# Two-layer gated block with a 64-expert layer: the order of the expert pairs on TensorE

**Profile.** One profiled execution on the slowest core, in us unless ns is written; L12 is line 12 of the kernel. 1 busy time (PEld: TensorE's weight loads), 2 busy tenths in 40 slices (PEclk: granted clock), 3 DMA queues, 4 the chain that ended last, 5 costly groups with the idle time before them and its releaser, 6 DMA issues.

```text
span 1116.7 us, 16206 instructions
## 1 busy us (share of the span) xinstructions
PE 1012.3 (91%) x6118; PEld 583.7 (52%) x6118; DVE 583.5 (52%) x1212; ACT 321.0 (29%) x463; POOL 484.4 (43%) x471
## 2 busy tenths in 40 slices
PE   7988889999999999999999886789999999997686
PEld 6975544554464554555544532337656655653232
DVE  3332553765856756757658534641544443443466
ACT  3421024124133322232240241331433333332121
POOL 1100023625756666637557286054245555445100
PEclk9998999999999999999999997899999999999799
DMA  8882079489490671652503132426879999983898
GB/s 308 299 330 94 32 270 369 181 332 336 174 342 3 211 302 43 250 219 95 192 1 115 78 123 108 188 117 256 285 296 407 375 377 356 376 323 151 321 415 342
DMA packets 93640, 262.27 MB, mean 235 GB/s; under 512 B 10470, under 2 KB 10598, under 8 KB 92800
## 3 DMA queue, kind: packets, MB, share of 16 engines
q1 hardware_dynamic: 43776, 146.18, 35.3%
q10 hardware_dynamic: 31872, 63.97, 15.2%
q0 software_dynamic: 17920, 51.15, 11.6%
HBM read 129.91 MB, written 139.72 MB: 241 GB/s over the span
## 4 chain that ended last, share of the span: by engine, by line
PE 72%; DMA 11%; DVE 8%; ACT 3%; issue 3%; another core or an unknown queue 1%; POOL 1%; SPq 0%; POOLq 0%; ACTq 0%; DVEq 0%
PE banks L1186 17%; PE banks L1194 11%; PE banks L1728 8%; PE banks L1287 6%; DMA e_eo<-y_d 5%; PE banks L1327 5%; PE banks L1738 4%; DVE t_nmx L1000 4%; PE banks L1345 4%; PE banks L1714 4%; DMA wdnT<-in_wud 3%; ACT t_probs L799 2%; PE banks L1208 2%; DMA wmix<-in_wud 2%; DMA wo<-in_wud 2%
## 5 line engine op out<-in xcount | busy, mean ns | idle before, releaser
L1564 POOL DMA_INDIRECT y_d<-e_eo,e_ids x128 | 125.1, 977 | 142.1 <-DVE e_eo L1652 109.1
L1000 DVE TENSOR_REDUCE t_nmx<-banks 128x4 f32<-128x2048 f32 x64 | 146.4, 2288 | 64.9 <-PE banks L1287 64.9
L708 POOL TENSOR_TENSOR t_psum<-t_psum,t_probs 128x512 f32<-128x512 f32 x112 | 138.5, 1269 | 72.8 <-ACT t_probs L799 70.7
L799 ACT ACTIVATE t_probs<-banks 128x2048 f32<-128x2048 f32 x56 | 105.2, 1878 | 127.7 <-PE banks L1330 97.1
L720 POOL DMA_INDIRECT xs_d<-r_norm,r_xaddr x96 | 96.7, 1007 | 45.6 <-issue 25.4
L1287 PE MATMUL banks<-b_key,b_qry 32*128 32x512 f32 x512 | 76.4, 667 | 27.4 <-DVE t_nmx L1000 18.7
L1327 PE MATMUL banks<-b_qry,b_key 32*128 32x512 f32 x512 | 73.7, 645 | 17.5 <-ACT t_probs L799 10.3
L708 POOL TENSOR_TENSOR t_psum<-t_probs,t_probs 128x512 f32<-128x512 f32 x56 | 72.0, 1321 | 26.5 <-ACT t_probs L799 19.2
L678 POOL TENSOR_TENSOR f_rstd<-f_veps,mhalf 128x2 f32<-128x2 f32 x24 | 17.0, 707 | 141.7 <-DVE f_veps L900 141.7
L1646 DVE TENSOR_TENSOR e_hT<-banks,e_gate 128x256 f32<-128x256 f32 x32 | 13.6, 425 | 120.2 <-PE banks L1738 64.8
L1186 PE MATMUL banks<-wmix,f_normT 128*128 128x256 f32 (+1 forms) x256 | 65.9, 409 | 3.9 <-issue 3.2
(11 more groups left out here) (211 smaller groups left out, 1559.8 us busy)
## 6 DMA issues: line engine op xcount, KB each, us to landing
xs_d<-zero ACTq DMA_DIRECT2D x32, 1056.0 KB, 9.1
e_xg<-xs_d SPq DMA_DIRECT2D x32, 1056.0 KB
y_d<-zero ACTq DMA_DIRECT2D x24, 1024.0 KB
e_xg<-y_d SPq DMA_DIRECT2D x16, 768.0 KB, 14.7
e_eo<-y_d SPq DMA_DIRECT2D x16, 768.0 KB, 14.0
wo<-in_wud SPq DMA_DIRECT2D x8, 768.0 KB
wupT<-in_wud SPq DMA_DIRECT2D x8, 768.0 KB
wdnT<-in_wud SPq DMA_DIRECT2D x8, 768.0 KB
```

What stands on the lines that cost most here:

```text
L708: ins = g_.tensor_tensor(psum0[:, q, :], first[:, q, :], probs[s % NP][:, q, :], ALU.add)
L799: A(probs[s % NP][:, :, :], quad[:, :, :], ACT.Exp, scale=SCALE1).then_inc(W["exp_ok"], 1)
L1000: V.tensor_reduce(nmx[g][:, m, :], quad[:, :, :], axis=AX.X, op=ALU.max, negate=True).then_inc(W["mx_ok"], 1)
L1564: g_.indirect_dma_start(out=y_d, out_offset=bass.IndirectOffsetOnAxis(ap=ids[:, HC * p + n:HC * p + n + 1], axis=0), in_=eo[u][:, n, :], i ...
```

**Old kernel.**

- median of 3 runs: 1119.48 us (1118.68 to 1120.7)
- profiled execution: 1118.6 us, span 1116.7 us
- TensorE matmul busy: 1012.3 us, 91%
- TensorE weight load busy: 583.7 us, 52%
- VectorE busy: 583.5 us, 52%
- GpSimd busy: 484.4 us, 43%
- ScalarE busy: 321.0 us, 29%
- DMA moved: 262.27 MB, mean 235 GB/s
- transposes, L1714, share of the chain that ended last: 4%
- up products, L1728, the same: 8%
- down products, L1738, the same: 4%

**Reference program.**

```python
def _L1_ffn_ref(x, w_gate, w_shared_up, w_shared_down, w_up, w_down):
    TOPK = 6
    CAP = 256
    x_flat = x.reshape(-1, C)                      # 2048 tokens x 512
    su = x_flat @ w_shared_up
    y_s, g_s = jnp.split(su, 2, axis=-1)
    shared = jax.nn.silu(g_s) * y_s @ w_shared_down
    scores = jax.nn.sigmoid(x_flat @ w_gate)
    _, topk_idx = jax.lax.top_k(scores, TOPK)
    w = jnp.take_along_axis(scores, topk_idx, axis=-1)
    w = w / w.sum(-1, keepdims=True)
    ...
    x_disp = jnp.zeros((E, CAP, C), x.dtype).at[flat_e, pos].set(x_flat[token_ids], mode='drop')
    up = jnp.einsum('ecd,edh->ech', x_disp, w_up)       # 64 experts, 256 rows, 512 -> 128
    g_r, v_r = jnp.split(up, 2, axis=-1)
    h_r = jax.nn.silu(g_r) * v_r
    out_r = jnp.einsum('ech,ehd->ecd', h_r, w_down)     # 64 -> 512
    y_ts = out_r[flat_e, pos_c]
    ...
    routed = (y_ts.reshape(N, TOPK, C) * w[:, :, None]).sum(axis=1)
    return (shared + routed).reshape(B, T, C)
```

**Modification.** One list, `pair_order()`, now gives the order in which TensorE, ScalarE and VectorE take the parts of the pairs, and the ring of banks follows it. For each two pairs p and p+1 it is: gate and value of p, gate and value of p+1, transposes of p+2 and of p+3, down products of p and of p+1. The last two pairs come as gate, value of 30, gate of 31, down of 30, value of 31, down of 31. The work, the buffers and the waits that guard them stay; the queues of SyncE and GpSimd keep their program.

```diff
--- before.py
+++ after.py
@@ -1445,28 +1445,27 @@
     return dict(sync=sync, gpsimd=gpsimd, scalar=scalar, vector=vector, tensor=tensor)
 
 
-def ring_turns(banks, tiles, halves):
-
-    fills = []
+def pair_order():
+
+    order = [("turn", 0), ("turn", 1)]
+    for p in range(0, PAIRS - 2, 2):
+        for q in (p, p + 1):
+            order += [("gate", q), ("value", q)]
+        order += [("turn", p + 2), ("turn", p + 3), ("down", p), ("down", p + 1)]
+    p = PAIRS - 2
+    return order + [("gate", p), ("value", p), ("gate", p + 1), ("down", p), ("value", p + 1), ("down", p + 1)]
+
+
+def ring_turns(order, banks, tiles, halves):
+
     turns = lambda p: [("turn", p, e, t) for e in range(tiles // halves) for t in range(halves)]
     downs = lambda p: [("down", p, t, e) for t in range(halves) for e in range(tiles // halves)]
-    for p in (0, 1):
-        fills += turns(p)
-    for p in range(PAIRS):
-        fills += turns(p + 2) if p + 2 < PAIRS else []
-        fills += [f for q in downs_after(p) for f in downs(q)]
+    fills = [f for kind, p in order if kind in ("turn", "down") for f in (turns if kind == "turn" else downs)(p)]
     copied = lambda kind, p, a, b: ("xA_ok", "xB_ok")[b] if kind == "turn" else ("oA_ok", "oB_ok")[b]
     slot_of = {f: i % banks for i, f in enumerate(fills)}
     before = {f: (copied(*fills[i - banks]), halves * fills[i - banks][1] + fills[i - banks][2] + 1)
               for i, f in enumerate(fills) if i >= banks}
     return slot_of, before
-
-
-def downs_after(p):
-
-    if p == PAIRS - 1:
-        return [p]
-    return [p - 1, p] if p == PAIRS - 2 else [p - 1][:p]
 
 
 def experts(nc, io, out, outer, mid, v):
@@ -1490,7 +1489,8 @@
     pU = [v["work"][HT], v["pV"]]
     pD = [v["quad"][:, k, :] for k in range(HC)]
     ring = pD + v["work"][0:HT]
-    slot_of, before = ring_turns(len(ring), HC, HT)
+    order = pair_order()
+    slot_of, before = ring_turns(order, len(ring), HC, HT)
 
     id_chain, id_ok, acc_in = sem("e_id_chain"), sem("e_id_ok"), sem("e_acc_in")
     x_in = [sem(f"e_x_in{u}") for u in range(XB)]
@@ -1590,21 +1590,20 @@
             act.wait_ge(W["raw_ok"], b + 1)
             A(shT[:, b, :], raw[b][:, S:2 * S], ACT.Silu).then_inc(W["es_ok"], 1)
 
-        for p in range(2):
-            for e in range(2):
-                turned(p, e)
-        act.preload_act_table(ACT.Silu)
-        for p in range(PAIRS):
-            if p + 2 < PAIRS:
+        for kind, p in order:
+            if kind == "gate" and p == 0:
+                act.preload_act_table(ACT.Silu)
+            if kind == "turn":
                 for e in range(2):
-                    turned(p + 2, e)
-            gated(p)
-            for q in downs_after(p):
+                    turned(p, e)
+            elif kind == "gate":
+                gated(p)
+            elif kind == "down":
                 for t in range(HT):
-                    evicted(q, t)
-            if 2 * p < NB:
-                for b in range(2 * p, 2 * p + 2):
-                    shared_silu(b)
+                    evicted(p, t)
+                if 2 * p < NB:
+                    for b in range(2 * p, 2 * p + 2):
+                        shared_silu(b)
         def scaled(i):
             since(act, half_mm, i - 1)
             for k in range(HALF):
@@ -1658,22 +1657,19 @@
             V.scalar_tensor_tensor(out=shT[:, b, :], in0=raw[b][:, 0:S], scalar=tg_f[:, 1:2], in1=shT[:, b, :],
                                    op0=ALU.mult, op1=ALU.mult).then_inc(W["shT_ok"], 1)
 
-        for p in range(2):
-            for e in range(2):
-                turned(p, e)
-            identify(p)
-        for p in range(PAIRS):
-            if p + 2 < PAIRS:
+        for kind, p in order:
+            if kind == "turn":
                 for e in range(2):
-                    turned(p + 2, e)
-                identify(p + 2)
-            hidden(p)
-            for q in downs_after(p):
+                    turned(p, e)
+                identify(p)
+            elif kind == "value":
+                hidden(p)
+            elif kind == "down":
                 for t in range(HT):
-                    evicted(q, t)
-            if 1 <= p <= NB // 2:
-                for b in range(2 * p - 2, 2 * p):
-                    shared_gate(b)
+                    evicted(p, t)
+                if 1 <= p <= NB // 2:
+                    for b in range(2 * p - 2, 2 * p):
+                        shared_gate(b)
 
         dve.wait_ge(acc_in, 16 * 4)
         links = 0
@@ -1740,25 +1736,22 @@
             last.then_inc(dn_mm, 1)
 
         pe.wait_ge(W["exp_ok"], 8 * NB)
-        for p in range(2):
-            for e in range(2):
-                transpose(p, e)
-                if p == 0 and e == 1:
-                    pe.wait_ge(W["x4T_ok"], T * NB)
-                    pe.wait_ge(W["sums_ok"], T * NB)
-                    pe.wait_ge(W["mark_ok"], NB - 1 + T)
-                    pe.wait_ge(W["route_ok"], NB - 1 + T)
-                    pe.wait_ge(W["raw_ok"], NB)
-        pe.wait_ge(W["kept_ok"], 2 * NB)
-        for p in range(PAIRS):
-            if p + 2 < PAIRS:
+        for kind, p in order:
+            if kind == "turn":
                 for e in range(2):
-                    transpose(p + 2, e)
-            for j in range(2):
-                up(p, j)
-            for q in downs_after(p):
+                    transpose(p, e)
+                if p == 0:
+                    for name, n in (("x4T_ok", T * NB), ("sums_ok", T * NB), ("mark_ok", NB - 1 + T), ("route_ok", NB - 1 + T), ("raw_ok", NB)):
+                        pe.wait_ge(W[name], n)
+            elif kind == "gate":
+                if p == 0:
+                    pe.wait_ge(W["kept_ok"], 2 * NB)
+                up(p, 0)
+            elif kind == "value":
+                up(p, 1)
+            else:
                 for t in range(HT):
-                    down(q, t)
+                    down(p, t)
 
         def halves(i):
             j = 2 * i
```

**After the run.** Slower: a run takes 3.1% more time than it did.

The changed kernel takes 1153.92 us (median of 8 runs, 1150.33 to 1158.94) against 1119.08 us for the kernel before: a ratio of 1.0312, 95% interval 1.0289 to 1.0335. It is slower by 35 us. The profiled execution took 1151.93 us, span 1150.0 us.

A forecast was written before the change was run, and what follows sets the result against it. TensorE's phase changes were taken to bound the early expert stage, DMA the later 150 us; of 10.8 us possible saving, 3 plus 2.5 us were kept: 1119.5 less 5.5 gives 1114 us, 8 times in 10 between 1107 and 1121.

The forecast's parts named there:

- the one on new waits: Expert stage: new waits should be short, the second gate half giving the first pair's Silu and product about 1.8 us.
- Three phase changes for two pairs instead of six: TensorE, expert stage: changes cost about 0.24 us each; saving about 0.36 us a pair, 10.8 us over 30 pairs.
- the prediction put eight of them at 0.20 us each: TensorE, expert stage: 8 down products about 0.20 us apart, 1.60 us of the 6.70 us estimated for a pair.
- The strongest other side: Later 20 pairs: bursts saturate DMA, late weights cost TensorE about 0.6 us a pair beyond its saving; about 1128 us; slower 0.17.
- The cut of the gain to 5.5 us on account of DMA: Expert stage: DMA 0.79 busy early, 1.01 later, so 3 us kept from the early part and 2.5 from the rest.
- The product at the last pair that stood 8.37 us: Last pair: the 8.37 us wait has no phase behind it that the change moves, so it was left as is.

**Why the prediction was wrong.**

The forecast was 1114 us, and the kernel took 1153.92 us.

- **The main cause, not in the sum: a longer run of scatters on GpSimd holds back TensorE's signals, and TensorE.** The step that failed is the one on new waits. The prediction said that the change adds no work and that new waits should be short, with about 1.8 us of gate products to cover the first pair's Silu and product, and put nothing for them into the sum. It looked at which instruction waits for which and not at what GpSimd does beside them. The results of two pairs are now evicted together, so GpSimd makes eight scatters in a row, 10 us, over the up products of the next couple. The semaphore of the second pair's gate products then changes 5.56 us after their end instead of 0.02, its Silu starts 5.6 us late, both copying engines stand behind it, and a couple of pairs takes 17.2 us instead of 14.84. TensorE stands as well, inside banks of transposes where the program waits for nothing, 17.0 us in the whole kernel; 16.1 of them lie in eleven couples that took 188.9 us, 31.2 more than with plain stores. With plain stores from SyncE in place of the scatters (and the accumulator's stall below removed) the new order took 1096.05 us, all couples at 14.34; with the scatters kept it took 1145.08, with scatters that move almost no data 1141.47, with the eight split into four and four 1126.04. Under the old order eight in a row took 1140.19 us, against 1119.92 with four.
- **Why the old order bore it.** There, with four scatters in a row, the hold fell mostly on one signal, that of the value products, 0.5 to 1.9 us late in 26 of the 29 pairs from 2 to 30; TensorE went on to the down products of the pair before and the transposes of a later pair and needed nothing of the late product for most of a pair. 7 of its 15 couples took 14.84 us, as they did without scatters; six longer couples and the last pair made up the 13 us that the scatters cost (1119.92 against 1106.58 us with plain stores). In the new order the second pair's up products and the transposes' copies stand right behind the late signal.
- **A second cause, also missed: 8.8 us.** SyncE's queue waits at the first accumulator load for the shared expert's products, and the last of these now came behind the down products of pair 4 instead of pair 3. The weights of pair 6, behind that load, were issued at 833.20 instead of 821.47 us, TensorE stood 8.9 us and then ran at a granted clock of 0.50 until 846.7, and one couple took 27.63 us. With these products one couple earlier the kernel took 1145.08 us.
- **The gain was real, and two thirds of its size.** Three phase changes for two pairs instead of six were priced at 0.72 us a couple, 10.8 us in all. With plain stores in place of the scatters a couple fell from 14.84 to 14.34, 0.50 us, or 7.5 us over 15 couples; the kernels, at 1106.58 and 1096.05 us and each against the kernel before on its chip, differ by 8.5. A part of the excess is the down products: the prediction put eight of them at 0.20 us each, 1.60, while the trace has two for every 0.425 us, 1.70, which takes 0.10 out of the 0.72.
- **The strongest other side named the wrong resource.** It had DMA saturated and weights late, about 1128 us. The new order ran at full pace with DMA 1.03 busy at 401 GB/s once the scatters were stores, and with DMA 0.66 busy it was nearly as slow as before (1141.47 against 1145.08 us) when the scatters moved almost nothing. Weights did come late once, by the order of SyncE's queue. The cut of the gain to 5.5 us on account of DMA had no ground with stores; with scatters no run prices it.
- **A row was misread.** The product at the last pair that stood 8.37 us "remote" was left aside as outside the change. It was the same hold in the old kernel: GpSimd scattered without a pause from 1016.03 to 1029.81, and the semaphore of the last value products, which ended at 1022.67, changed at 1028.10. In two pairs of the middle, VectorE's product started about 1 us after the end of GpSimd's fourth scatter (942.75 behind 941.75, 950.39 behind 949.44). Put beside GpSimd's rows, these told that results come late while scatters run, and the change was about to double every run.

What stays open is by what path GpSimd's scatters hold TensorE and its signals. The runs show that the scatters' data are not needed, and in the couple looked at ScalarE's and VectorE's signals pass; whether it is GpSimd's work or the scatters' packets, still as many without their data, and what the engines share, no run shows.

**What to carry to other kernels.**

When an order groups work on one engine, look at what it groups on the engines behind it: here the down products of two pairs side by side made one run of eight scatters out of two runs of four, and the scatters' price rose from 13 us (1119.92 against 1106.58 with plain stores) to 49 us (1145.08 against 1096.05), where the order itself gave 8.5. A wait that a profile puts to nothing it knows is worth a look at the semaphore times, above all when it ends shortly after another engine's run of work. And a load queue that waits in order for something unrelated carries every later load with it, so each wait in the queue has to be placed again when the order changes.

**What the runs showed of the hardware.**

- While GpSimd makes indirect scatters (1.28 us each, start to start), TensorE's semaphore updates come late: in one couple in time (0.02 us) with two scatters made, 1.6 us late at the fourth, 5.56 us late in a run of eight. They then come out 0.06 us apart. In the same couple signals of VectorE and ScalarE passed within 0.02 us.
- TensorE itself stands then, before products that the program lets go: 29 times inside a bank of transposes, 17.0 us, with eight scatters in a row in the new order; 18 times among up products, 12.3 us, with eight in a row in the old order; in these two phases not once with four in a row or with plain stores.
- The hold does not need the scatters' data: with DMA at 0.66 busy instead of 0.90 the second Silu still came 4.1 to 5.6 us late in 13 of 16 couples.
- After TensorE had stood since 832.6 its granted clock was 0.50 from 836.5 to 846.7, the lower of its levels of 1.2 and 2.4 GHz, and 32 up products took 6.24 us instead of 3.67.
- A change between transposes, up and down products (tiles of 128x128, 128x64 and 64x128) costs TensorE about 0.17 us on average: three fewer in two pairs saved 0.50 us. The Trainium skill (TensorEngine Tiling (Array Packing), "Key Properties") says that a change of the tiling mode drains the engine; the 0.17 us fit that, and no run here shows the drain itself.
